# Attention and feed-forward in one kernel on eight cores: the order in which VectorE takes the maxima of the weights, from the third head's stage on

## The chip, the cores and the metric

The kernel runs on one Trainium2 chip, on its eight cores at once. Each core takes 16 of the 128 sequences and computes its part alone, with no exchange. The metric is the device time in microseconds of the slowest core. A core has TensorE (matmuls, PE in the profile), VectorE (DVE), ScalarE (ACT), GpSimd (POOL) and SyncE (SP, here only a queue of DMA issues).

## What is computed

`x` is 128 sequences of 32 tokens of 512 numbers. A 32 x 32 matrix chosen by each sequence mixes its tokens; grouped attention with 32 query heads on 8 key/value heads follows, then a base matrix with a low-rank addition, a quantized feed-forward matrix, and two residual sums.

```
mixed  = einsum('bct,bcd->bdt', x, weights[condition])
qkv    = mixed @ w_qkv.T                     # 4096 queries, 1024 keys, 1024 values
scores = einsum('bskgd,btkd->bkgst', q, k) / sqrt(128)      # causal, softmax
x      = x + (probs @ v) @ w_dense.T
low    = (x @ lora_A[label]) @ lora_B_w.T * 0.5
x      = x + (x @ W.T + low) @ (scale * (qweight - zero_point)).T + bias
```

## The kernel before

Precision is the reason for most of the work beside the matmuls. Each float32 matrix is split into a high and a low half in float16, and a product is made of three matmuls (high with high, high with low, low with high). Before a matrix can be split it has to be scaled by a power of two, and the power comes from the largest absolute value in the matrix.

**How a weight gets ready.** Weights come in pieces of 128 x 1024 float32 (512 KB; one piece, `w_rank`, is half as wide). SyncE issues the transfer of a piece once the buffer that it overwrites has been split. `pair_max` on VectorE (line 500) waits for the landing and takes the maxima of the 128 rows into one column of `BM`. When all pieces of a group are in, TensorE multiplies these columns by ones (`bound`, line 822, an `L831` matmul in the profile), so that every partition sees the maxima of all; `bound` waits for a count of finished maxima, `bmax_done`, which the list `maxima_at` gives. VectorE turns the product into the scale (`scales`, line 512). ScalarE then makes the high half and scales the piece in place (`split`), and GpSimd subtracts to make the low half (line 330). Only then can TensorE use the piece.

**The stages.** There is one stage for each key/value head, `i` from 0 to 7; "stage i" here means that turn of the loops at lines 684 (VectorE), 438 (ScalarE) and 947 (TensorE). In stage i TensorE does this, in this order: the keys of head i (`KT`), the bound of the dense matrix of head i-1 (event `d{i-1}`), the first queries (`QT`), `attend(i-1)`, the queries `QT+1`, `QT+2`, `QT+3`, the bound of the weights of head i+1, the first quarter of the dense product of head i-1, the scores of head i, the other three quarters, the values of head i (`VT`). A projection is 12 matmuls of 128 x 512 into one of two banks of PSUM, `pP`. It may start only when VectorE has read the projection before last out of its bank (`bank_free`, line 837, semaphore `p_lo`).

In the last stage (i = 7) the bound of the base matrix (event `base`) stands between `QT+2` and `QT+3`, and that of the feed-forward matrix (`ffn`) inside the values. The base matrix comes in three pieces, FB0, FB1 and the half piece FB2; the feed-forward matrix in two, FQ0 and FQ1, which VectorE has to convert from integers first (`dequantize`, line 598).

**The order of the maxima.** Each engine works through its own instructions in the order written. VectorE's maxima are taken from one list, `AHEAD` (line 193): for each head j from 2 on the three pieces of its projections (w j,0 to w j,2) and the two of the dense matrix of head j-1 (d j-1,0 and d j-1,1); then the dense matrix of head 7, the base matrix, the feed-forward matrix. The table `MAXIMA` says, for stage i, how many are taken from the list at each of six places: (0) after the low half of the keys, (1) after that of `QT+1`, (2) after that of `QT+2`, (3) ahead of the first update of `X2`, (4) after the low half of the probabilities, (5) after the low half of the values. A stage without an entry has (1, 1, 1, 0, 1, 1). In the last stage three more are taken outside of the table, by `next_max(1)`: between the two `dequantize` steps, ahead of `projected(i, QT + 2)`, and after `scales("base")`.

Of the kernel before, what the change touches and what calls it, by code (L numbers as in the profile page):

```python
# [12 lines left out]
def build_program(nc, shapes):  # L13
# [5 lines left out]
    B, S, E, NCOND, NLAB, R, KV, G = shapes  # L19
# [38 lines left out]
    with ctx:  # L58
# [279 lines left out]
        def _(act):  # L338
# [43 lines left out]
            def projected(i, t):  # L382
                act.wait_ge(s["p_done"], number(i, t) + 1)
                if i == "fold":
                    if t == 0:
                        act.wait_ge(s["undo_ready"], 1)
                    high, src = (BST[:, :], pP[number(i, t) % 2][:, :]) if t == NC else (projection(i, t)[0][0], projection(i, t)[1])
                    at = int(t == NC)
                    act.activation(high, src, ACT.Copy, scale=fold_undo[:, at:at + 1]).then_inc(s["p_hi"], 1)
                    return  # L390
                if i == 1 and t == KT:
                    act.wait_ge(s["s_done"], 1)
                (high, _), src = projection(i, t)
                act.activation(high, src, ACT.Copy, scale=EVICT).then_inc(s["p_hi"], 1)  # L394
# [88 lines left out]
        def _(dve):  # L483
# [191 lines left out]

            MAXIMA = {1: (0, 1, 0, 2, 1, 1), KV - 3: (1, 1, 1, 0, 1, 2), KV - 2: (1, 1, 1, 1, 1, 1), KV - 1: (1, 1, 0, 0, 0, 0)}

            def event(j):  # L680
                scales(j)
# [2 lines left out]
            for i in range(1, KV):  # L684
                maxima = MAXIMA.get(i, (1, 1, 1, 0, 1, 1))
                last = i == KV - 1
# [104 lines left out]
        def _(pe):  # L791
# [30 lines left out]
            def bound(e):  # L822

                at, _, groups, width = columns[e]
                n = event_number(e)
                if n == 0:
                    pe.wait_ge(s["ones_ready"], 1)
                else:
                    pe.wait_ge(s["bound_read"], n)
                pe.wait_ge(s["bmax_done"], maxima_at[e])  # L830
                mm(pT[:, 0:groups * width], ones[:, :], BM[:, at:at + groups * width], start=True, stop=True  # L831
                   ).then_inc(s["bound_done"], 1)
# [272 lines left out]
```

## Time and profile before

| | us |
|---|---|
| median of 3 runs | 291.46 |
| lowest and highest | 290.52, 291.65 |
| the profiled execution's own time | 289.85 |
| its span, first to last instruction, slowest core (core 7) | 288.1 |
| spans of the eight cores | 284.9 to 288.1 |
| busy time of PE, DVE, ACT, POOL on core 7 | 270.1, 212.0, 157.5, 101.9 |

The profiled execution is some 1.6 us below the median, and its time is 1.8 us more than its span, which is what lies around the first and the last instruction. All times of the rows further down are of core 7, from the start of its span. Two neighbouring matmuls overlap, so that the start of one to the start of the next tells more than a length does.

### The profile page before, as it was taken

How to read it: one execution, taken by the hardware profiler on the slowest of the kernel's cores; microseconds unless marked ns; L12 is line 12 of the kernel's file. 1: busy time of each engine (PE TensorE's matmuls, PEld its weight loads, DVE VectorE, ACT ScalarE, POOL GpSimd, SP SyncE). 2: the span in 40 equal slices, each digit the busy share in tenths (PEclk: the TensorE clock that was granted, in tenths of full speed). 3: DMA queues.
4: the chain of work that ended last, by engine and by line, in shares of the span. 5: the costliest groups of instructions: out<-in, count | busy, mean ns of one | idle time of the engine just before them, and what ended most of it. 6: DMA issues, size and time to landing. Idle time of an engine off the chain costs nothing.

```text
span 288.1 us, 5512 instructions; the slowest of 8 cores (284.9 to 288.1 us)
## 1 busy us (share of the span) xinstructions
PE 270.1 (94%) x2287; PEld 148.4 (52%) x2287; DVE 212.0 (74%) x371; ACT 157.5 (55%) x204; POOL 101.9 (35%) x63
## 2 busy tenths in 40 slices
PE   4798998899999999999999999999999899999993
PEld 1685453336444644464446444644464644445782
DVE  0796977997779687968796878888879775653463
ACT  2056657456755585558554846484548699622010
POOL 4012252317142614251435133523352387107200
PEclk9999999999999999999999999999999999999998
DMA  5996741224230513051305140002640000000005
GB/s 143 323 341 226 263 137 42 87 107 144 76 115 35 160 60 122 27 179 42 135 14 177 44 143 5 0 2 77 255 146 2 0 2 0 2 0 2 0 0 146
DMA packets 8808, 27.24 MB, mean 95 GB/s; under 512 B 1488, under 2 KB 1872, under 8 KB 8656
## 3 DMA queue, kind: packets, MB, share of 16 engines
q1 hardware_dynamic: 8064, 26.30, 27.9%
q10 hardware_dynamic: 720, 0.59, 0.8%
q8 instruction: 18, 0.29, 0.4%
q14 instruction: 6, 0.05, 0.0%
HBM read 25.84 MB, written 1.05 MB: 93 GB/s over the span
## 4 chain that ended last, share of the span: by engine, by line
PE 70%; DVE 14%; ACT 7%; DMA 3%; issue 2%; POOL 1%; SPq 0%; DVEq 0%; ACTq 0%
PE pP L863 25%; PE pD L926 23%; PE pP L850 6%; PE pP L886 5%; DMA RQ<-w_heads 3%; DVE BM L492 3%; ACT RQ L379 2%; PE pA L986 2%; ACT WQ L377 2%; PE pS L914 2%; DVE AHL L561 2%; PE pT L831 2%; DVE QHL L498 2%; PE pS L898 1%; PE pD L811 1%
## 5 line engine op out<-in xcount | busy, mean ns | idle before, releaser
L863 PE MATMUL pP<-CHL,WQ 128*128 128x512 f16 x468 | 105.1, 379 | 1.5 <-DVE WQ L498 1.0
L926 PE MATMUL pD<-AHL,WD 128*128 128x512 f16 x384 | 85.7, 379 | 1.3 <-issue 0.6
L330 POOL TENSOR_TENSOR WQ<-RQ,WQ 128x1024 f16<-128x1024 f32 (+1 forms) x27 | 56.3, 2098 | 65.3 <-ACT RQ L379 65.3
L863 PEld LDWEIGHTS pP<-CHL,WQ 128*128 128x128 f16 x468 | 44.7, 99 | 52.4 <-DVE WQ L498 1.1
L926 PEld LDWEIGHTS pD<-AHL,WD 128*128 128x128 f16 x384 | 36.8, 99 | 44.6 <-issue 2.5
L330 POOL TENSOR_TENSOR WD<-RD,WD 128x1024 f16<-128x1024 f32 x16 | 34.1, 2131 | 70.3 <-ACT RD L379 70.3
L377 ACT ACTIVATE WQ<-RQ,SC 128x1024 f16<-128x1024 f32 (+1 forms) x27 | 30.3, 1122 | 8.9 <-DVE SC L522 8.9
L492 DVE TENSOR_REDUCE BM<-RQ 128x1 f32<-128x1024 f32 (+1 forms) x29 | 34.3, 1194 | 1.1 <-DMA RQ<-w_heads 0.8
L498 DVE SCALAR_TENSOR_TENSOR QHL<-pP,QHL 128x512 f16<-128x512 f32 x32 | 22.0, 689 | 16.2 <-ACT QHL L394 16.2
L568 DVE SCALAR_TENSOR_TENSOR X<-pD,undo,X 128x512 f32<-128x512 f32 x32 | 23.6, 737 | 11.8 <-PE pD L926 11.7
L379 ACT ACTIVATE RQ<-RQ,SC 128x1024 f32<-128x1024 f32 (+1 forms) x27 | 30.2, 1118 | 0.0
L394 ACT ACTIVATE QHL<-pP 128x512 f16<-128x512 f32 x32 | 19.1, 598 | 13.3 <-PE pP L863 13.1
L850 PEld LDWEIGHTS pP<-WQ,CHL 128*128 128x128 f16 x384 | 22.2, 98 | 2.1 <-POOL WQ L327 0.5
L850 PE MATMUL pP<-WQ,CHL 128*128 128x128 f16 x384 | 23.1, 219 | 0.2 <-POOL WQ L327 0.2
L377 ACT ACTIVATE WD<-RD,SC 128x1024 f16<-128x1024 f32 x16 | 18.5, 1158 | 7.5 <-DVE SC L522 7.5
L403 ACT ACTIVATE pS<-S,undo 128x512 f32<-128x512 f32 x8 | 5.5, 692 | 29.6 <-DVE S L583 29.6
L492 DVE TENSOR_REDUCE BM<-RD 128x1 f32<-128x1024 f32 x16 | 19.4, 1210 | 0.1
L379 ACT ACTIVATE RD<-RD,SC 128x1024 f32<-128x1024 f32 x16 | 18.5, 1153 | 0.0
L335 POOL TENSOR_SCALAR XN<-X,bias 128x512 f32<-128x512 f32 x4 | 7.4, 1842 | 18.0 <-DVE X L568 18.0
L886 PE MATMUL pP<-WQ 128*128 128x512 f16 x60 | 13.3, 379 | 0.2 <-POOL WQ L330 0.2
L498 DVE SCALAR_TENSOR_TENSOR VHL<-pP,VHL 128x512 f16<-128x512 f32 x8 | 5.5, 691 | 9.1 <-ACT VHL L394 9.1
L394 ACT ACTIVATE KHL<-pP 128x512 f16<-128x512 f32 x8 | 4.8, 595 | 12.7 <-PE pP L863 11.5
(124 smaller groups left out, 297.0 us busy)
## 6 DMA issues: line engine op xcount, KB each, us to landing
RQ<-w_heads SPq DMA_DIRECT2D x24, 512.0 KB, 4.5
RD<-w_dense SPq DMA_DIRECT2D x16, 512.0 KB, 3.3
X<-x_cols SPq DMA_DIRECT2D x1, 1024.0 KB, 18.5
RQ<-w_base SPq DMA_DIRECT2D x2, 512.0 KB, 7.2
RQ<-q_ffn SPq DMA_DIRECT2D x2, 512.0 KB, 4.2
out<-XN SPq DMA_DIRECT2D x3, 256.0 KB, 3.3
XN<-x_rows ACTq DMA_DIRECT2D x2, 256.0 KB, 6.8
XN<-x_rows SPq DMA_DIRECT2D x2, 256.0 KB, 6.6
```

Source lines behind the costliest of these rows:

```text
L330: pool.tensor_tensor(part(pair, 1), raw(pair), part(pair, 0), ALU.subtract).then_inc(s["w_lo"], 1)
L335: pool.tensor_scalar(XB[:, c, :], X2[:, c, :], bias[:, c:c + 1], None, ALU.add).then_inc(s["xb_ready"], 1)
L377: act.activation(part(pair, 0), raw(pair), ACT.Copy, scale=scale[e, g])
L379: act.activation(raw(pair), raw(pair), ACT.Copy, scale=scale[e, g]).then_inc(s["w_scaled"], 1)
L394: act.activation(high, src, ACT.Copy, scale=EVICT).then_inc(s["p_hi"], 1)
L492: return dve.tensor_reduce(dst, src, AX.X, ALU.max, apply_absolute_value=True)
L498: dve.scalar_tensor_tensor(dst, src, by, high, ALU.mult, ALU.subtract).then_inc(s[done], 1)
L568: dve.scalar_tensor_tensor(X2[:, c, :], pD[c % 2][:, :], undo[i][:, 4:5], X2[:, c, :], ALU.mult, ALU.add).then_inc(s["x2_done"], 1)
L850: last = mm(pP[number(i, VT) % 2][:, n * P:(n + 1) * P], CHL[:, h, c, n * P:(n + 1) * P], head_piece(i, VT, w, c), start=(c == 0 and h + w ...
L863: last = mm(pP[number(i, t) % 2][:, :], head_piece(i, t, w, c), CHL[:, h, c, :], start=(c == 0 and w + h == 0), stop=(c == NC - 1 and w == 1))
L886: last = mm(pP[number("fold", ic) % 2][:, :], base[:, w, tile, c * P:(c + 1) * P], ffn[:, h, mc, :], start=(mc == 0 and w + h == 0), stop= ...
L926: last = mm(pD[c % 2][:, :], WD[i % 2][:, w, c, g * P:(g + 1) * P], AHL[:, h, g, :], start=(g == 0 and w + h == 0), stop=(g == G - 1 and w ...
```

## The change

The table `MAXIMA` gets an entry for stage 2, with one maximum at place (3) where there was none, and the last stage loses the one at place (1). The lists `AHEAD` and `maxima_at`, all transfers and all other engines stay as they are.

```diff
-            MAXIMA = {1: (0, 1, 0, 2, 1, 1), KV - 3: (1, 1, 1, 0, 1, 2), KV - 2: (1, 1, 1, 1, 1, 1), KV - 1: (1, 1, 0, 0, 0, 0)}
+            MAXIMA = {1: (0, 1, 0, 2, 1, 1), 2: (1, 1, 1, 1, 1, 1), KV - 3: (1, 1, 1, 0, 1, 2), KV - 2: (1, 1, 1, 1, 1, 1),
+                      KV - 1: (1, 0, 0, 0, 0, 0)}
```

Since all maxima come from one list, the extra one in stage 2 moves each later maximum to the place of the one ahead of it in the list, up to the last stage.

VectorE from the end of stage 2 into stage 3, before. `RD` are pieces of dense matrices, `RQ` those of projections, base and feed-forward; the semaphore behind "waits" tells the piece (`rd_in01` is the second of an even head's dense matrix, `rq_in00` to `rq_in02` the three of an even head):

```order
L596 TENSOR_TENSOR PHL<-pS,PHL 128x512 [waits pr_hi]
L492 TENSOR_REDUCE BM<-RD 128x1 [waits rd_in00]
L568 SCALAR_TENSOR_TENSOR X<-pD,undo,X 128x512 [waits d_done]
L498 SCALAR_TENSOR_TENSOR VHL<-pP,VHL 128x512 [waits p_hi]
L492 TENSOR_REDUCE BM<-RD 128x1 [waits rd_in01]
L498 SCALAR_TENSOR_TENSOR KHL<-pP,KHL 128x512 [waits p_hi]
L518 TENSOR_REDUCE PW<-pT 128x1 [waits bound_done]
L521 TENSOR_SCALAR PW<-PW 128x1 [waits bound_read]
L522 TENSOR_SCALAR SC<-PW 128x1 [waits chain]
L492 TENSOR_REDUCE BM<-RQ 128x1 [waits rq_in00,scaled]
```

The same place in the changed kernel:

```order
L596 TENSOR_TENSOR PHL<-pS,PHL 128x512 [waits pr_hi]
L492 TENSOR_REDUCE BM<-RD 128x1 [waits rd_in01]
L568 SCALAR_TENSOR_TENSOR X<-pD,undo,X 128x512 [waits d_done]
L498 SCALAR_TENSOR_TENSOR VHL<-pP,VHL 128x512 [waits p_hi]
L492 TENSOR_REDUCE BM<-RQ 128x1 [waits rq_in00]
L498 SCALAR_TENSOR_TENSOR KHL<-pP,KHL 128x512 [waits p_hi]
L518 TENSOR_REDUCE PW<-pT 128x1 [waits bound_done]
L521 TENSOR_SCALAR PW<-PW 128x1 [waits bound_read]
L522 TENSOR_SCALAR SC<-PW 128x1 [waits chain]
L492 TENSOR_REDUCE BM<-RQ 128x1 [waits rq_in01,scaled]
```

Ahead of the keys' low half, `KHL`, stood the dense matrix's second maximum (`rd_in01`), and now the next head's first (`rq_in00`); the second dense maximum stands between the probabilities' low half and the update of `X2`, the first before this stretch; behind `scales` comes the next head's second (`rq_in01`) in place of its first.

VectorE in the last stage, from `scales` of the dense matrices on, before. The base matrix's pieces are `rq_in00`, `rq_in01` and `rq_in02`, the feed-forward matrix's `rq_in10` and `rq_in11`:

```order
L492 TENSOR_REDUCE BM<-RQ 128x1 [waits rq_in00,scaled]
L603 TENSOR_SCALAR RQ<-RQ,fsc 128x1024 [waits fsc_in,rq_in10]
L492 TENSOR_REDUCE BM<-RQ 128x1 [waits rq_in01]
L498 SCALAR_TENSOR_TENSOR QHL<-pP,QHL 128x16x32 [waits p_hi]
L539 TENSOR_SCALAR undo<-PW,undo 128x1
L603 TENSOR_SCALAR RQ<-RQ,fsc 128x1024 [waits rq_in11,chain]
L561 TENSOR_TENSOR AHL<-pS,AHL 128x4x128 [waits a_hi]
L561 TENSOR_TENSOR AHL<-pA,AHL 128x4x128 [waits a_hi] x2
L561 TENSOR_TENSOR AHL<-pT,AHL 128x4x128 [waits a_hi]
L498 SCALAR_TENSOR_TENSOR QHL<-pP,QHL 128x16x32 [waits p_hi]
L492 TENSOR_REDUCE BM<-RQ 128x1 [waits rq_in02]
L492 TENSOR_REDUCE BM<-RQ 128x1 [waits rq_in10,ffn_ready]
```

The same place in the changed kernel:

```order
L492 TENSOR_REDUCE BM<-RQ 128x1 [waits rq_in01,scaled]
L603 TENSOR_SCALAR RQ<-RQ,fsc 128x1024 [waits fsc_in,rq_in10]
L492 TENSOR_REDUCE BM<-RQ 128x1 [waits rq_in02]
L498 SCALAR_TENSOR_TENSOR QHL<-pP,QHL 128x16x32 [waits p_hi]
L539 TENSOR_SCALAR undo<-PW,undo 128x1
L603 TENSOR_SCALAR RQ<-RQ,fsc 128x1024 [waits rq_in11,chain]
L561 TENSOR_TENSOR AHL<-pS,AHL 128x4x128 [waits a_hi]
L561 TENSOR_TENSOR AHL<-pA,AHL 128x4x128 [waits a_hi] x2
L561 TENSOR_TENSOR AHL<-pT,AHL 128x4x128 [waits a_hi]
L498 SCALAR_TENSOR_TENSOR QHL<-pP,QHL 128x16x32 [waits p_hi]
L492 TENSOR_REDUCE BM<-RQ 128x1 [waits rq_in10,ffn_ready]
L498 SCALAR_TENSOR_TENSOR QHL<-pP,QHL 128x16x32 [waits p_hi]
```

The base matrix's third maximum (`rq_in02`) stood behind the low half of `QT+1` (the second `QHL` row) and now stands ahead of the low half of `QT` (the first); its first maximum has left the stage.

## Rows read from the trace of the kernel before

**Rows 1.** The page: span, and busy us of each engine with its share.

```profile
span 288.1 us, 5512 instructions; the slowest of 8 cores (284.9 to 288.1 us)
...
PE 270.1 (94%) x2287; PEld 148.4 (52%) x2287; DVE 212.0 (74%) x371; ACT 157.5 (55%) x204; POOL 101.9 (35%) x63
```

**Rows 2.** Cores: span and granted clock, here the lowest clock of the eight.

```profile
core 3: 285.5 us, clock 0.993
```

**Rows 3.** Waits: engine line waited for, us in total, times, longest us.

```profile
PEld pT L831 <- issue: 8.9, 14, 1.6
...
PE pT L831 <- DVE BM L492: 2.9, 4, 1.2
```

**Rows 4.** Timeline, PE in stage 3: start, us, what, count, [idle before].

```profile
97.29 2.75 PE L863 MATMUL pP<-CHL,WQ 128*128 128x512 f16 x12
100.09 0.36 PE L831 MATMUL pT<-BM,ones 128*128 128x3 f32 x2
100.30 2.75 PE L863 MATMUL pP<-CHL,WQ 128*128 128x512 f16 x12
...
103.77 7.94 PE L863 MATMUL pP<-CHL,WQ 128*128 128x512 f16 x36
111.75 0.36 PE L831 MATMUL pT<-BM,ones 128*128 128x6 f32 x2
111.97 2.75 PE L926 MATMUL pD<-AHL,WD 128*128 128x512 f16 x12
```

**Rows 5.** Timeline, VectorE in stage 3: the two maxima ahead of those bounds.

```profile
98.73 1.21 DVE L492 TENSOR_REDUCE BM<-RD 128x1 f32<-128x1024 f32 x1
...
110.40 1.21 DVE L492 TENSOR_REDUCE BM<-RQ 128x1 f32<-128x1024 f32 x1
```

**Rows 6.** Timeline, PE in stages 6 and 7.

```profile
189.57 7.94 PE L863 MATMUL pP<-CHL,WQ 128*128 128x512 f16 x36
197.35 0.28 PE L831 MATMUL pT<-BM,ones 128*128 128x6 f32 x2
197.49 2.75 PE L926 MATMUL pD<-AHL,WD 128*128 128x512 f16 x12
...
211.41 2.75 PE L863 MATMUL pP<-CHL,WQ 128*128 128x512 f16 x12
214.21 0.36 PE L831 MATMUL pT<-BM,ones 128*128 128x6 f32 x2
...
217.88 5.35 PE L863 MATMUL pP<-CHL,WQ 128*128 128x512 f16 x24
224.40 0.36 PE L831 MATMUL pT<-BM,ones 128*128 128x4 f32 x2 [1.17 <-DVE BM L492]
224.62 2.75 PE L863 MATMUL pP<-CHL,WQ 128*128 128x512 f16 x12
```

**Rows 7.** Timeline, VectorE in stages 6 and 7.

```profile
193.91 1.21 DVE L492 TENSOR_REDUCE BM<-RQ 128x1 f32<-128x1024 f32 x1
...
199.89 1.22 DVE L492 TENSOR_REDUCE BM<-RD 128x1 f32<-128x1024 f32 x1
...
214.83 0.69 DVE L498 SCALAR_TENSOR_TENSOR KHL<-pP,KHL 128x512 f16<-128x512 f32 x1 [0.78 <-ACT KHL L394]
...
217.90 1.21 DVE L492 TENSOR_REDUCE BM<-RQ 128x1 f32<-128x1024 f32 x1
219.03 0.68 DVE L498 SCALAR_TENSOR_TENSOR QHL<-pP,QHL 128x512 f16<-128x512 f32 x1
...
222.99 0.68 DVE L498 SCALAR_TENSOR_TENSOR QHL<-pP,QHL 128x512 f16<-128x512 f32 x1
223.59 1.80 DVE L492 TENSOR_REDUCE BM<-RQ 128x1 f32<-128x512 f32 x2
```

**Rows 8.** The page's DMA issues: KB each, median us from issue to landing.

```profile
RD<-w_dense SPq DMA_DIRECT2D x16, 512.0 KB, 3.3
```

**Rows 9.** Timeline, SyncE's queue: issue of the last dense matrix, two transfers.

```profile
195.02 4.13 SPq L269 DMA_DIRECT2D RD<-w_dense  x2
```

## The prediction

> **What bounds the kernel now.** First the page's busy times: on core 7, the slowest, TensorE works 270.1 of 288.1 us, VectorE 212.0, ScalarE 157.5, GpSimd 101.9 [rows 1]. The granted clock is not the reason for the rest: the lowest of the eight cores has 0.993, practically the upper of the two levels, 2.4 GHz [rows 2]. So the end is set by TensorE, and a change of VectorE's order can gain only where TensorE stands still for VectorE.
>
> Second, the waits. The `bound` matmul waited 2.9 us for maxima, in 4 places, 1.2 us in the longest. The list has a second row for it, easily passed over: its weight load stood idle 14 times for 8.9 us, 1.6 at most, put down to "issue", which names no releaser [rows 3]. Without the longest that is 7.3 us in 13 places, and the question is whether these too are waits for maxima.
>
> Third, the timelines around such bounds. In stage 3 the keys begin at 97.29, the bound at 100.09 and the next matmul at 100.30; later a run of 36 matmuls begins at 103.77, its bound at 111.75, and the dense product at 111.97 [rows 4]. VectorE's maxima of just these groups run 98.73 to 99.94 and 110.40 to 111.61 [rows 5]. Both bounds begin 0.15 and 0.14 us after the maximum ends. In stage 6 the same run of 36 begins at 189.57, the bound at 197.35 and the dense product at 197.49 [rows 6], and there the head's last maximum was one place earlier, started at 193.91 and over at 195.12, long before [rows 7]. From the run's begin to the dense product that is 8.20 us in stage 3 and 7.92 in stage 6: **a bound that the maximum reaches last costs 0.28 us more than a free one**. Free cadence is (197.35 - 189.57) / 36 = 0.216 us a matmul, and 0.14 for the bound. For the keys' bound the same sum gives 12 x 0.216 + 0.14 = 2.73 where 100.30 - 97.29 = 3.01 was measured, again 0.28. In stage 7 the keys begin at 211.41 and their bound at 214.21, 2.80 later, as in stage 3 (2.80) [rows 4, 6]: the pattern is the same from stage to stage, since the maximum there follows work that TensorE itself paces.
>
> Last, the long wait: in stage 7, 24 matmuls from 217.88 would be over at 217.88 + 24 x 0.216 = 223.06, but the base bound begins at 224.40 and `QT+3` at 224.62, after FB2's maximum, the first of the pair from 223.59 [rows 6, 7].
>
> **The change part by part.**
>
> *Removed from stage 3 on, the short waits.* The dense matrix's second maximum moves from behind the values' low half to ahead of the third update, and the next head's third from behind `QT+2` to behind `QT+1`, where stage 6 has it already. Bounds set free: those of d2 to d6 (stages 3 to 7), five, and those of heads 4, 5 and 6 (stages 3, 4 and 5), three. Stage 6's head bound is free already; stage 2's own two keep their maxima where they were. Eight x 0.28 = 2.24 us, of which the one in stage 7 is counted below, so 7 x 0.28 = **1.96 us**. What comes next there is nothing with a wait of its own: TensorE goes on with projections whose banks were read long before, as it does behind stage 6's free bound.
>
> *Removed in stage 7, the long wait.* FB2's maximum goes ahead of the first queries' low half and FB0's leaves the stage. What is late next is VectorE itself: `QT+3` needs the bank that the low half of `QT+1` reads. That ran from 222.99 for 0.68; it stands 8.16 us behind the keys' low half at 214.83, an unbroken row of VectorE work [rows 7]. In that row one full maximum (217.90 to 219.03, 1.13) gives way to a half one. The pair from 223.59 ends at 225.39 and a full maximum lasts 1.21, so the half one takes up 225.39 - 1.21 - 223.59 = 0.59. The low half then begins at 214.83 + 8.16 - 1.13 + 0.59 = 222.45 and ends at 223.13; with the 0.15 that TensorE needs behind a VectorE step (above), `QT+3` starts at 223.28 in place of 224.62: **1.34 us**. Were VectorE not in the way it would be 223.06 + 0.14 - 0.28 = 222.92, a gain of 1.70. So TensorE still waits 0.36 us there, and the keys' bound of stage 7 brings nothing by itself. I take 1.34; bounds 1.2 (the delay behind VectorE counted twice) and 1.70.
>
> *Added, one maximum in stage 2 at place (3).* It costs VectorE 1.13 us ahead of the first update and the softmax. I put it at nothing: stage 6 has a maximum at just this place (199.89) and no TensorE wait behind it. The cover is that the third dense quarter, which needs this update, starts only two quarters and the scores later: 197.49 + 24 x 0.216 + some 0.8 = 203.5 in stage 6, where the update starts at about 201.0 and should take about 0.7, like other VectorE passes of 128 x 512 [rows 6, 7]. That leaves 1.8 us; without the cover it would cost up to 1.13.
>
> *Moved.* Nothing on ScalarE, GpSimd and SyncE's queue changes place, and no transfer's trigger does, for it is the split, not the maximum, that frees a buffer. But each maximum now wants its piece one place earlier. The tightest is the first piece of the last dense matrix, wanted at 199.89 in stage 6. It is issued at 195.02 [rows 9] and such a transfer takes 3.3 us [rows 8], so it is there at 198.3, 1.6 us early. The other pieces have been issued longer ago.
>
> *Sum.* 1.96 + 1.34 = 3.30 us. The profiled execution took 289.85 and would take 286.55; taken from the median, 291.46 - 3.30 = **288.2 us**, 1.1% less. All eight cores do the same work with nothing between them, and I take the same gain for each.
>
> **The rivals.**
>
> *Only the long wait goes.* The short gaps may belong to the bound, a small float32 matmul, and not to the maximum; the waits name the maxima for only 4 of them, and a gap of equal length in every stage looks like a fixed cost. Against it stands stage 6's bound, the same instruction, without the gap. Then 291.46 - 1.34 = 290.1 us, within 0.5%. Chance 0.09.
>
> *The short waits come back in part.* ScalarE or VectorE could be late next behind a free bound, as VectorE is in stage 7. For: VectorE is busy 74% [rows 1]. Half of 1.96 then stays: 289.1 us. Chance 0.06.
>
> *A maximum is too early for its transfer (slower).* In stage 6 the piece wanted at 199.89 has 1.6 us in hand. If it is later, VectorE stands, and with it the first update and the softmax; TensorE feels it after another 1.8 us. It has to be late by 1.6 + 1.8 = 3.4 us to cost anything, by 3.4 + 3.3 = 6.7 to eat the gain, and by 8.2 to be slower by over 0.5%, a landing 11.5 us after its issue; 10 us of lateness would give 293.3 us. Chance 0.03. By the Trainium skill, "TensorE: Matmul & The Clock Gate", section "Architectural detail: the array is 16× 32×32, not 1× 128×128", VectorE's queue is strictly first in, first out; by that rule a maximum that waits for a landing holds all behind it, which speaks against moving it forward, while a later place would let the work ahead of it through. Every row above agrees with it; no row shows a maximum of the stages 3 to 7 waiting for data.
>
> *The clock falls.* TensorE gets denser by about 1.1%. If a die then got a lower clock, a fall by (3.3 + 1.5) / 270.1 = 1.8% would make the kernel slower by over 0.5%: 292.9 us or more. Against it: all cores are dense now, and the lowest has 0.993 [rows 2]. Chance 0.01.
>
> *The change does not do what it says.* `bound` waits for a count; if something else were the last of it (the reading of the bound before, say), nothing moves: 291.5 us. Against it: the same 0.15 us behind the maximum at both bounds of stage 3. Chance 0.03.
>
> **How the numbers follow.** The forecast has 0.78. About 0.5%, 1.46 us, is what a measurement of this kernel can tell from no change. Faster by more: the forecast and the partial case, 0.78 + 0.06 = 0.84. Within it: only the long wait, or nothing, 0.09 + 0.03 = 0.12. Slower: 0.03 + 0.01 = 0.04. The range: the largest sum is 8 x 0.28 + 1.42 = 3.66 (both limits off), 287.8 us, and medians of few runs move by some 0.5, as the three runs (290.52 to 291.65) do, so 287.3. Upward it takes in the partial case (289.1) and the case of the long wait alone (290.1), with 0.2 for the runs: 290.3.
>
> **What would show it.** Right: in stages 3 to 5 a bound begins 0.216 us after the matmul ahead of it in both places, and a maximum has ended long before; the stages 3 to 5 take 0.56 us less each; the weight load's idle at `L831` falls from 14 times to about 5; in stage 7 the base bound has no wait for a maximum, and `QT+3` starts 0.15 us behind the low half of `QT+1`; no maximum waits for a transfer. Wrong: the short gaps stay though the maxima are early (first rival), or new waits of projections or of `attend` for `QHL` or `AHL` appear (second), or the maximum of `RD` in stage 6 waits for a landing (third).

## The result, and the profile after

| | before | after |
|---|---|---|
| median of 4 runs, us | 291.53 | 287.56 |
| lowest and highest, us | 290.52, 291.65 | 287.13, 287.91 |
| span of the slowest core in the profiled execution, us | 288.1 | 285.4 |

The ratio is 0.9892, with a 95% interval of 0.9865 to 0.992: faster by 0.8 to 1.35%. Predicted were 288.2 us and a ratio of 0.989. The ratios in this text are those on record, which are not quite the quotients of the medians (0.9864 here, just below the interval), so the last few tenths of a microsecond of a median are not to be relied on. Run once more beside the experiments, the changed kernel had 287.5 us against 291.18, a ratio of 0.9867 (0.984 to 0.9893).

The page of the changed kernel, span and busy time. The change adds one line to the file, so that lines behind it have a number one higher: `bound` is now `L832`, a projection `L864`, the dense product `L927`.

```profile
span 285.4 us, 5512 instructions; the slowest of 8 cores (281.9 to 285.4 us)
...
PE 266.2 (93%) x2287; PEld 147.9 (52%) x2287; DVE 211.8 (74%) x371; ACT 156.8 (55%) x204; POOL 102.0 (36%) x63
```

The waits for the bounds and behind them (as [rows 3]: us in total, times, longest):

```profile
PEld pT L832 <- issue: 2.5, 4, 0.9
...
PE pT L832 <- DVE BM L492: 1.2, 2, 0.7
...
PE pP L864 <- DVE QHL L498: 0.6, 2, 0.4
```

The weight load's idle at a bound fell from 14 places and 8.9 us to 4 places and 2.5 us. What is left lies ahead of stage 3. Nine of the ten that are gone are bounds that the change frees; the tenth is the first bound of the kernel, ahead of all that the change moves, and in the second profile of the changed kernel it is there again (5 places). A new wait has come: TensorE for VectorE's `QHL`, the second of its two places.

TensorE in stage 3, changed kernel (answers to [rows 4]):

```profile
98.31 2.75 PE L864 MATMUL pP<-CHL,WQ 128*128 128x512 f16 x12
100.90 0.28 PE L832 MATMUL pT<-BM,ones 128*128 128x3 f32 x2
101.04 2.75 PE L864 MATMUL pP<-CHL,WQ 128*128 128x512 f16 x12
...
104.50 7.94 PE L864 MATMUL pP<-CHL,WQ 128*128 128x512 f16 x36
112.28 0.28 PE L832 MATMUL pT<-BM,ones 128*128 128x6 f32 x2
112.42 2.75 PE L927 MATMUL pD<-AHL,WD 128*128 128x512 f16 x12
```

and VectorE's maxima ahead of the same two bounds (answers to [rows 5]; the first is now the dense matrix's second, ahead of the fourth update, the other the next head's third, behind `QT+1`):

```profile
96.19 1.21 DVE L492 TENSOR_REDUCE BM<-RD 128x1 f32<-128x1024 f32 x1
...
108.84 1.21 DVE L492 TENSOR_REDUCE BM<-RQ 128x1 f32<-128x1024 f32 x1
```

The maxima end at 97.40 and 110.05, over 2 us ahead of the bounds. From the keys' start to the matmul behind their bound it takes 101.04 - 98.31 = 2.73 us in place of 3.01, and from the run of 36 to the dense product 112.42 - 104.50 = 7.92 in place of 8.20. Both are 0.28 less, and both are the numbers of the free bound of stage 6 before.

TensorE in stage 7 (answers to [rows 6]):

```profile
210.47 2.75 PE L864 MATMUL pP<-CHL,WQ 128*128 128x512 f16 x12
213.06 0.28 PE L832 MATMUL pT<-BM,ones 128*128 128x6 f32 x2
...
216.67 5.35 PE L864 MATMUL pP<-CHL,WQ 128*128 128x512 f16 x24
221.86 0.28 PE L832 MATMUL pT<-BM,ones 128*128 128x4 f32 x2
222.33 2.75 PE L864 MATMUL pP<-CHL,WQ 128*128 128x512 f16 x12 [0.19 <-DVE QHL L498]
```

and VectorE there (answers to [rows 7]):

```profile
213.89 0.69 DVE L498 SCALAR_TENSOR_TENSOR KHL<-pP,KHL 128x512 f16<-128x512 f32 x1 [0.77 <-ACT KHL L394]
...
216.95 0.68 DVE L492 TENSOR_REDUCE BM<-RQ 128x1 f32<-128x512 f32 x1
...
221.51 0.68 DVE L498 SCALAR_TENSOR_TENSOR QHL<-pP,QHL 128x512 f16<-128x512 f32 x1
```

The base bound no longer waits: 221.86 is 24 matmuls after 216.67. `QT+3` starts at 222.33, 0.14 us after the low half of `QT+1` ends (221.51 + 0.68 = 222.19), with a wait that the profile now puts down to `QHL`. From the low half of the keys to that of `QT+1` VectorE has 221.51 - 213.89 = 7.62 us of unbroken work, in place of 8.16. From the keys' start to `QT+3` it is 11.86 us in place of 13.21, 1.35 less.

The added maximum in stage 2 with the update behind it, and the tightest piece's maximum in stage 6, both without a wait for a landing:

```profile
86.51 1.22 DVE L492 TENSOR_REDUCE BM<-RD 128x1 f32<-128x1024 f32 x1
87.65 0.74 DVE L568 SCALAR_TENSOR_TENSOR X<-pD,undo,X 128x512 f32<-128x512 f32 x1
...
198.95 1.22 DVE L492 TENSOR_REDUCE BM<-RD 128x1 f32<-128x1024 f32 x1
```

Stages 3, 4 and 5 took 28.60 us each before (the keys' bounds stand at 100.09, 128.69, 157.29 and 185.89 in its timeline), and now 84.12 / 3 = 28.04 us. This view has the busy time of the engines in stages 3 to 5 together and in stage 6 (us of stretch, then busy us of PE, weight load, DVE, ACT, POOL, then clock, DMA share and GB/s):

```profile
98.31:182.43 84.12, 84.12 (x771) 44.69 (x769) 66.63 (x111) 51.66 (x66) 32.20 (x16) 1.00 0.28 90
182.43:210.47 28.04, 28.04 (x259) 14.87 (x257) 24.27 (x39) 17.11 (x22) 10.03 (x6) 1.00 0.29 101
```

In stages 3 to 6 TensorE is now busy the whole time, as far as the profile can see.

The start and the end of an execution vary by chance, and by more than any single term here. So the table below takes, on each core, the stretch from the bound of d0 (the last bound ahead of stage 1) to that of ffn (stage 7), the start of one `bound` matmul to that of another in the timeline. It holds all that the change moves (behind it TensorE's last group of matmuls starts 54.0 to 54.1 us after the ffn bound on every core of the kernel before and of both profiles of the changed one), and on the eight cores of a kernel it agrees within 0.1 us, with one exception.

```
kernel                                    d0 bound to ffn bound, us      less than before
before                                    190.86 to 190.91               -
changed                                   187.55 to 187.61               3.3
changed, again                            187.56 to 187.57               3.3
only the last stage's part                189.52 to 189.56               1.3
only stages 3 to 6                        188.91 to 188.92               2.0
extra maximum in stage 1                  186.57 to 186.58               4.3
the same, again                           186.56 to 186.59               4.3
and FB1 in stage 6                        186.23 to 186.24               4.6
the same, again                           186.22 to 186.25               4.6
two places forward                        188.59 to 191.47               -0.6 to 2.3
```

### The profile page after: what moved, and what is told of

Same layout as the page of the kernel before. It is cut to its first block, busy times and chain, and to the rows that moved or that the text cites. A ratio compares the mean times of both kernels' runs of the same rounds, so it can differ in the third digit from the quotient of the medians.

```text
span 285.4 us, 5512 instructions; the slowest of 8 cores (281.9 to 285.4 us)
## 1 busy us (share of the span) xinstructions
PE 266.2 (93%) x2287; PEld 147.9 (52%) x2287; DVE 211.8 (74%) x371; ACT 156.8 (55%) x204; POOL 102.0 (36%) x63
## 4 chain that ended last, share of the span: by engine, by line
PE 71%; DVE 15%; ACT 6%; DMA 3%; issue 2%; POOL 1%; DVEq 0%; SPq 0%; ACTq 0%
PE pP L864 25%; PE pD L927 23%; PE pP L851 6%; PE pP L887 5%; DMA XN<-x_rows 3%; ACT RQ L379 2%; DVE BM L492 2%; PE pA L987 2%; ACT WQ L377 2%; PE pS L915 2%; DVE QHL L498 2%; DVE AHL L561 2%; PE pS L899 1%; PE pA L812 1%; PE pS L987 1%
## 5 line engine op out<-in xcount | busy, mean ns | idle before, releaser
L864 PE MATMUL pP<-CHL,WQ 128*128 128x512 f16 x468 | 105.0, 379 | 1.6 <-DVE WQ L498 1.0
L927 PE MATMUL pD<-AHL,WD 128*128 128x512 f16 x384 | 85.7, 379 | 1.3 <-issue 0.6
L864 PEld LDWEIGHTS pP<-CHL,WQ 128*128 128x128 f16 x468 | 44.6, 99 | 52.6 <-DVE WQ L498 1.1
L927 PEld LDWEIGHTS pD<-AHL,WD 128*128 128x128 f16 x384 | 36.9, 99 | 44.6 <-issue 2.5
```

The lines of the kernel that those rows point to most:

```text
L864: last = mm(pP[number(i, t) % 2][:, :], head_piece(i, t, w, c), CHL[:, h, c, :], start=(c == 0 and w + h == 0), stop=(c == NC - 1 and w == 1))
L927: last = mm(pD[c % 2][:, :], WD[i % 2][:, w, c, g * P:(g + 1) * P], AHL[:, h, g, :], start=(g == 0 and w + h == 0), stop=(g == G - 1 and w ...
```

## Experiments

All are the kernel before with another `MAXIMA`; their line numbers are those of before. The first four ran on one chip, with 291.18 us for the kernel before.

**The changed kernel again.**

> The changed kernel once more, beside its two halves. Theory (short waits 7 x 0.28 = 1.96 us and the stage-7 wait 1.34 us, 3.30 in all): 1.1% faster than before, ratio 0.989. Rival (something beside the waits of the bounds adds to the gain, as 291.53 to 287.56 between the medians would suggest): ratio 0.986.

Measured: 287.5 us, ratio 0.9867 (0.984 to 0.9893). The interval holds the theory's 0.989 and the rival's 0.986. The stretch decides where the times can't: 187.57 us, 3.3 less than before, as in the first profile. What the medians show beyond that (3.7 us here, 4.0 in the first measurement) is not explained by the change; both intervals hold 3.3 us.

**Only the last stage's part.** The move begins in stage 6.

```diff
-            MAXIMA = {1: (0, 1, 0, 2, 1, 1), KV - 3: (1, 1, 1, 0, 1, 2), KV - 2: (1, 1, 1, 1, 1, 1), KV - 1: (1, 1, 0, 0, 0, 0)}
+            MAXIMA = {1: (0, 1, 0, 2, 1, 1), KV - 3: (1, 1, 1, 0, 1, 2), KV - 2: (1, 1, 1, 1, 2, 1), KV - 1: (1, 0, 0, 0, 0, 0)}
```

> The order of the maxima moves forward only from stage 6 on: two are taken after the low half of the probabilities there, and the last stage has the new order. The bounds of stages 3 to 5 and the keys' bound of stage 6 keep their maxima last. Theory: in stage 7 the keys' start to the start of QT+3 falls from 13.21 to 11.86 us, the stages before keep 28.60 and 28.32 us; 1.34 us less in all, ratio 0.995. Rival (the long wait was the whole gain): ratio 0.989.

Measured: 289.98 us, ratio 0.9954 (0.9936 to 0.9972). TensorE, stage 3 and stage 7:

```profile
97.97 2.75 PE L863 MATMUL pP<-CHL,WQ 128*128 128x512 f16 x12
100.77 0.35 PE L831 MATMUL pT<-BM,ones 128*128 128x3 f32 x2
...
212.09 2.75 PE L863 MATMUL pP<-CHL,WQ 128*128 128x512 f16 x12
...
223.48 0.28 PE L831 MATMUL pT<-BM,ones 128*128 128x4 f32 x2
223.96 2.75 PE L863 MATMUL pP<-CHL,WQ 128*128 128x512 f16 x12 [0.20 <-DVE QHL L498]
```

Stage 3 is as before (2.80 us from the keys to their bound), stage 7 as in the changed kernel: 223.96 - 212.09 = 11.87 us from the keys to `QT+3`. The whole stretch is 1.34 us shorter. The long wait was 1.34 us of the gain, no more.

**Only stages 3 to 6.** The place won in stage 2 is given back in stage 6.

```diff
-            MAXIMA = {1: (0, 1, 0, 2, 1, 1), KV - 3: (1, 1, 1, 0, 1, 2), KV - 2: (1, 1, 1, 1, 1, 1), KV - 1: (1, 1, 0, 0, 0, 0)}
+            MAXIMA = {1: (0, 1, 0, 2, 1, 1), 2: (1, 1, 1, 1, 1, 1), KV - 3: (1, 1, 1, 0, 1, 2), KV - 2: (1, 1, 1, 0, 1, 1), KV - 1: (1, 1, 0, 0, 0, 0)}
```

> The order moves forward in stage 2 and is given back in stage 6 (no maximum at place 3 there), so that the last stage is that of before. Theory: stages 3, 4 and 5 take 28.04 us from keys to keys in place of 28.60, stage 6 28.04 in place of 28.32, and stage 7 keeps its long wait and its 13.21 us; 1.96 us less, ratio 0.993. Rival (the short gaps belong to the bound, not to the maximum): 28.60 stays, ratio 1.000.

Measured: 288.83 us, ratio 0.9913 (0.9892 to 0.9935). TensorE, stage 3 and stage 7:

```profile
96.10 2.75 PE L863 MATMUL pP<-CHL,WQ 128*128 128x512 f16 x12
98.69 0.28 PE L831 MATMUL pT<-BM,ones 128*128 128x3 f32 x2
...
208.26 2.75 PE L863 MATMUL pP<-CHL,WQ 128*128 128x512 f16 x12
...
221.25 0.36 PE L831 MATMUL pT<-BM,ones 128*128 128x4 f32 x2 [1.17 <-DVE BM L492]
221.47 2.75 PE L863 MATMUL pP<-CHL,WQ 128*128 128x512 f16 x12
```

Now it is stage 3 that is free (98.69 - 96.10 = 2.59 us from the keys to their bound) and stage 7 that has the old waits, 13.21 us from the keys (208.26) to `QT+3`. The stretch is 1.96 us shorter. The two halves, 1.34 and 1.96, add up to the whole, 3.30. The rival that the short gaps are the bound's own cost has fallen: each goes when its maximum is early, and comes back when it is late.

**The extra maximum in stage 1.** This frees stage 2 as well.

```diff
-            MAXIMA = {1: (0, 1, 0, 2, 1, 1), KV - 3: (1, 1, 1, 0, 1, 2), KV - 2: (1, 1, 1, 1, 1, 1), KV - 1: (1, 1, 0, 0, 0, 0)}
+            MAXIMA = {1: (0, 1, 0, 2, 2, 1), KV - 3: (1, 1, 1, 0, 1, 2), KV - 2: (1, 1, 1, 1, 1, 1), KV - 1: (1, 0, 0, 0, 0, 0)}
```

> The extra maximum is taken in stage 1, after the low half of the probabilities, and not in stage 2 ahead of the first update; all later places are those of the changed kernel. That frees stage 2's two bounds as well. Theory: the keys' bound there stands 0.85 us behind the matmul ahead of it and would stand 0.22 behind, with 0.07 less behind the bound 0.70 us; the head's bound gives another 0.28; 0.98 us less than the changed kernel, and VectorE's 1.12 us of idle ahead of the values' low half in stage 1 takes the moved maximum in. Ratio to before 0.985. Rival (stage 1 has no room on VectorE, and the values' low half comes later): stage 1 gets longer by up to 1.1 us and the ratio stays at 0.989.

Measured: 286.64 us, ratio 0.9844 (0.9818 to 0.9869). The keys and their bound in stage 2, before:

```profile
68.26 2.75 PE L863 MATMUL pP<-CHL,WQ 128*128 128x512 f16 x12
71.49 0.35 PE L831 MATMUL pT<-BM,ones 128*128 128x3 f32 x2 [0.48 <-DVE BM L492]
```

and with the extra maximum in stage 1:

```profile
68.49 2.75 PE L863 MATMUL pP<-CHL,WQ 128*128 128x512 f16 x12
71.08 0.28 PE L831 MATMUL pT<-BM,ones 128*128 128x3 f32 x2
```

The bound's distance from the keys falls from 3.23 to 2.59 us. VectorE at the end of stage 1: two maxima in a row, an update (left out here), and the values' low half without idle time:

```profile
66.77 2.33 DVE L492 TENSOR_REDUCE BM<-RD 128x1 f32<-128x1024 f32 x2
...
69.76 0.69 DVE L498 SCALAR_TENSOR_TENSOR VHL<-pP,VHL 128x512 f16<-128x512 f32 x1
```

The stretch is 0.98 us shorter than the changed kernel's, as the theory had it. Before, VectorE had waited 1.12 us for ScalarE ahead of that low half; the moved maximum takes 1.12 us and fills this time.

**FB1's maximum moved out of stage 7 too** (diff against the kernel above). Another chip, with 290.59 us for the kernel before, beside the experiment after this one.

```diff
-            MAXIMA = {1: (0, 1, 0, 2, 2, 1), KV - 3: (1, 1, 1, 0, 1, 2), KV - 2: (1, 1, 1, 1, 1, 1), KV - 1: (1, 0, 0, 0, 0, 0)}
+            MAXIMA = {1: (0, 1, 0, 2, 2, 1), KV - 3: (1, 1, 1, 0, 1, 2), KV - 2: (1, 1, 1, 1, 1, 2), KV - 1: (0, 0, 0, 0, 0, 0)}
```

> As the kernel with the extra maximum in stage 1, and FB1's maximum leaves the last stage too: stage 6 takes FB0 and FB1 after the values' low half, and of the base matrix only FB2 is left in stage 7. Theory (behind the freed base bound TensorE waits for VectorE, whose row from the keys' low half to that of QT+1 sets the start of QT+3): the row gets a full maximum, 1.13 us, shorter, the keys' low half comes 0.3 us later, so QT+3 no longer waits; from the matmul ahead of the base bound to QT+3 it takes 0.36 us in place of 0.70, 0.34 us less than with the extra maximum in stage 1 alone, ratio to before 0.983. Rival (QT+3 waits for something else, the low halves of AHL or the base bound itself): 0.70 stays.

Measured: 286.56 us, ratio 0.9861 (0.9837 to 0.9885). TensorE in stage 7, the base bound and `QT+3`:

```profile
218.28 0.28 PE L831 MATMUL pT<-BM,ones 128*128 128x4 f32 x2
218.42 2.75 PE L863 MATMUL pP<-CHL,WQ 128*128 128x512 f16 x12
```

VectorE: the two maxima, the keys' low half, and that of `QT+1`:

```profile
208.34 2.33 DVE L492 TENSOR_REDUCE BM<-RQ 128x1 f32<-128x1024 f32 x2
210.59 0.68 DVE L498 SCALAR_TENSOR_TENSOR KHL<-pP,KHL 128x512 f16<-128x512 f32 x1
...
217.42 0.68 DVE L498 SCALAR_TENSOR_TENSOR QHL<-pP,QHL 128x512 f16<-128x512 f32 x1
```

`QT+3` starts 0.14 us behind the bound, with no wait. The stretch is 0.34 us shorter again, on every core. So it was VectorE's row of work that held `QT+3` in the changed kernel: the row is now 217.42 - 210.59 = 6.83 us, and the whole 0.34 us is gone with it. The times do not show this gain: the ratio is 0.9861 here against 0.9844 on the other chip, and in this profile the stretch behind the ffn bound took 60.0 to 60.7 us, where the kernel without the FB1 move had 59.2 to 60.7. See the last experiment.

**All maxima two places forward.** The piece is wanted before it lands.

```diff
-            MAXIMA = {1: (0, 1, 0, 2, 1, 1), KV - 3: (1, 1, 1, 0, 1, 2), KV - 2: (1, 1, 1, 1, 1, 1), KV - 1: (1, 1, 0, 0, 0, 0)}
+            MAXIMA = {1: (0, 1, 0, 2, 1, 1), 2: (1, 1, 1, 1, 1, 2), KV - 3: (1, 1, 1, 0, 1, 2), KV - 2: (1, 1, 1, 1, 1, 1), KV - 1: (0, 0, 0, 0, 0, 0)}
```

> All maxima two places forward from stage 2 on. In stages 3 to 5 the pieces have landed long before and nothing changes against the changed kernel. In stage 6 the two pieces of the last dense matrix are wanted some 2.2 and 3.3 us before they land. Theory (VectorE holds all behind such a maximum; TensorE feels it after about 1.3 us at the low half of QT+3 and about 1.8 us at the first update): TensorE waits some 0.2 us ahead of the scores, 1.6 ahead of the third and 0.9 ahead of the fourth dense quarter of stage 6, and saves 0.3 in stage 7; 2.3 us slower than the changed kernel, about 1.0 faster than before, ratio to before 0.996. Rival (VectorE's idle time of the stage hides it): as the changed kernel, ratio 0.987 or below.

Measured: 290.33 us, ratio 0.9982 (0.9964 to 1.0). Nearly the whole gain is gone. VectorE in stage 6, the two maxima of the last dense matrix and the first update:

```profile
196.22 1.22 DVE L492 TENSOR_REDUCE BM<-RD 128x1 f32<-128x1024 f32 x1 [2.28 <-DMA RD<-w_dense]
...
201.81 1.22 DVE L492 TENSOR_REDUCE BM<-RD 128x1 f32<-128x1024 f32 x1 [2.78 <-DMA RD<-w_dense]
202.95 0.74 DVE L568 SCALAR_TENSOR_TENSOR X<-pD,undo,X 128x512 f32<-128x512 f32 x1
```

TensorE: the scores, and the second, the third and the fourth quarter of the dense product (the first starts at 195.15):

```profile
198.09 0.85 PE L898 MATMUL pS<-QHL,KHL 128*32 128x128 f16 x48 [0.19 <-DVE QHL L498]
198.88 2.76 PE L926 MATMUL pD<-AHL,WD 128*128 128x512 f16 x12
203.79 2.75 PE L926 MATMUL pD<-AHL,WD 128*128 128x512 f16 x12 [2.15 <-issue]
207.26 2.75 PE L926 MATMUL pD<-AHL,WD 128*128 128x512 f16 x12 [0.72 <-issue]
```

The maxima wait 2.28 and 2.78 us for their transfers, and TensorE then waits for the scores' queries and twice for an update: the third quarter starts 0.10 us after the update ends (202.95 + 0.74 = 203.69). The mechanism is as expected, the size was too small. From start to start, against the changed kernel, the scores come 0.26 us later (198.09 - 195.15 = 2.94 in place of 2.68), the third quarter 2.32 (203.79 - 198.88 = 4.91 in place of 2.59) and the fourth 0.88 (207.26 - 203.79 = 3.47 in place of 2.59); stage 7 saves 0.34. Together that is the 3.1 us which core 7 lost against the changed kernel, where 2.3 were expected, and the term that was too small is the third quarter's, put at 1.6.

The cause of the scatter in the table, 188.6 to 191.5 us from core to core, is the second of the two transfers. From its issue to its landing it took 3.1, 3.4, 3.5 and 3.6 us on the four cores whose stretch is 188.6 to 189.0 us, and 4.9, 4.9, 5.2 and 5.2 us on the four with 190.3 to 191.5 (core 7: 5.2). In the kernel before the same transfer took 3.4 to 5.3 us, and the stretches agreed within 0.1: a landing that nothing waits for is free, late or not.

**The last two kernels of this kind side by side.** The extra maximum in stage 1, and with FB1 in stage 6; the kernel before had 290.88 us.

> The kernel with the extra maximum in stage 1 once more, side by side with the one below. The stretch from the bound of d0 to that of ffn is 186.57 us on each core again; ratio to before 0.985.

> The kernel with FB0 and FB1 in stage 6 once more. In its first profile the stretch from the ffn bound to the end was 60.0 to 60.7 us on all eight cores, where the others have 59.1 to 60.9 with most below 60, though TensorE's part of it was equal to 0.02 us. Theory (chance of the start and of the output transfers): the stretch is spread from 59.1 up this time, the d0 to ffn stretch is 186.24 us, and the ratio to before is 0.984, 0.001 below the kernel above, which the times cannot tell apart. Rival (the order costs 1 us at the end): all eight cores have over 60.0 us again and the ratio is 0.001 to 0.003 above that of the kernel above.

Measured: 286.39 us, ratio 0.9851 (0.9814 to 0.9889), and 286.17 us, ratio 0.9832 (0.9805 to 0.9858). The stretches came out at 186.57 and 186.23 us again. Behind the ffn bound the second kernel took 59.8 to 60.8 us, the first 59.5 to 60.9, so the theory and the rival each miss in part: the cores with over 60.0 were five of eight and not all, but none was near 59.1. The second kernel is the best of the study by its stretch. The times put it 0.2% ahead of the first in this run and 0.2% behind across chips; they don't tell the two apart. Both are faster than the changed kernel by their stretches, by 1.0 and 1.3 us.

## Why the prediction was right

The median of 287.56 us lies in the range of 287.3 to 290.3, but near its lower end and 0.6 us below the forecast; the stretches are what bears the terms out.

- **What bounds the kernel.** Right. The gain came where TensorE stood still for VectorE, and nowhere else.
- **The short waits cost 0.28 us each, and seven of them count.** Right, to 0.01 us: 1.96 us by itself in the kernel with only stages 3 to 6. The step on which it rested was to compare two like bounds of one kernel, one whose maximum was last and one whose maximum was early, instead of asking the list of waits. That list names `BM` in 4 places only, and puts the short ones down to "issue".
- **The long wait gives 1.34 us, because VectorE is late next.** Right, 1.34 in the kernel with only the last stage's part and 1.35 in the changed one. Of the 0.36 us that were to be left, the profile has 222.33 - 221.86 - 0.14 = 0.33, and the kernel with FB1 in stage 6 took 0.34 away.
- **The added maximum in stage 2 costs nothing.** Right: it starts at 86.51, the update follows at 87.65, and the stretch has no room for another term. The cover was put at 1.8 us from stage 6. In stage 6 of the changed kernel the update ends at 200.09 + 0.74 = 200.83, and the third quarter starts at 200.01 + 2.59 = 202.60, 1.77 us later.
- **The pieces are there in time.** Right for one place forward. That there was something behind the risk is shown by the kernel with two places.
- **The weight load's idle.** About 5 places were forecast; 4 were left in one profile and 5 in the other.
- **The sum and the time.** The stretch fell by 3.3 us of 3.30 forecast. The median fell by 4.0 and 3.7 us in the two measurements; the stretch shows no part of the rest, and what varies at both ends of an execution is in the last section.
- **What missed.** No term of the sum. Three things beside it: the dense matrix's second maximum was said to move ahead of the third update, and it stands ahead of the fourth (97.32 in the changed kernel, behind the maximum at 96.19). In the rival on the transfers, 10 us of lateness was given 293.3 us; by that rival's own steps (6.7 us eat the gain) it is 291.5 + 3.3 = 294.8. And the rival looked at the first piece of the last dense matrix and at the page's median landing of 3.3 us. In the kernel with two places forward the second piece is the dearer one, issued 3.7 us behind the first and landing up to 5.2 us after that.
- **The clock.** The mean clocks of the changed kernel's profile look lower, 0.981 on core 5. That is in the first 50 us, ahead of the first maximum that the change adds (86.51 on core 7), so the change had no part in it (core 5, before and behind 50 us; the clock is the number after the engines):

```profile
0.00:50.00 50.00, 40.23 (x343) 25.15 (x343) 33.43 (x68) 23.75 (x32) 13.10 (x21) 0.90 0.65 212
50.00:285.00 235.00, 228.26 (x1956) 124.33 (x1944) 178.40 (x303) 133.26 (x173) 88.81 (x43) 1.00 0.21 71
```

In the second profile of the same kernel no core was below 0.994.

The Trainium skill's rule that VectorE's queue is strictly first in, first out ("TensorE: Matmul & The Clock Gate", section "Architectural detail: the array is 16× 32×32, not 1× 128×128") agrees with the kernel two places forward: the update stood behind the maximum that waited 2.78 us for its landing.

## What to carry to other kernels

A wait that ends just before the engine would have been free hardly shows in a list of waits; look for two instructions of one kind at different distances from their neighbours, and multiply the difference by the number of stages. Work that only has to be done some time before its use goes into the consumer's past as far as its data allow, and no further: one place earlier gave 1.1%, two places gave nearly all of it back, because VectorE took its work in order and passed the waits of 2.28 and 2.78 us on to all that followed. When a long wait goes, work out the chain of the engine that made it up to the next use of its results, for that gives the size of the gain.

## What was not expected of the hardware

Two stretches that the change doesn't touch vary by about as much as its terms or more. The d0 bound starts 34.7 to 37.7 us into the span on the eight cores of the kernel before, and the end varies by 1.6 us in the changed kernel. At the start, VectorE's wait for the input rows, before and changed (core 7):

```profile
DVE xrow L492 <- DMA XN<-x_rows: 3.2, 1, 3.2
```

```profile
DVE xrow L492 <- DMA XN<-x_rows: 5.7, 1, 5.7
```

At the end, SyncE's wait for the output, changed kernel, core 7 and core 2:

```profile
SPq L58 <- DMA out<-XN: 2.4, 1, 2.4
```

```profile
SPq L58 <- DMA out<-XN: 4.0, 1, 4.0
```

TensorE starts its last group of matmuls 54.09 and 54.08 us behind the ffn bound on these two cores, but the spans end 59.09 and 60.68 us behind it: the 1.6 us lie in the output transfers. In both profiles of the kernel with FB1 in stage 6 this last wait was 3.1 us or more on all eight cores, where the changed kernel had 2.3 to 4.0 in its two profiles. One reading is that it grows when the cores write their outputs close together: in the kernel with two places forward, whose stretches differ most from core to core, it was 2.4 to 2.7 us on all eight. Whether it is that or the order was not tried and stays open.

A bound whose maximum is last costs more than its own delay. Its matmul starts 0.21 us later than a free one (2.80 against 2.59 us behind the keys' start), but the next matmul 0.28 us later. The profile shows the weight load idle ahead of such a bound ("issue") and not ahead of a free one. In the kernel before, it starts 0.03 us ahead of the matmul at the late bound of stage 3 (111.72 and 111.75) and 0.22 us ahead at the free one of stage 6 (197.13 and 197.35). So the rest is likely the load that can't be hidden; that was not measured by itself.
